# First rows of a pre-norm attention layer: prologue by halves, with identity transposes on TensorE ahead of it

### Which function is being tuned?

```python
def layer(x, W_Q, W_K, W_V, W_O, b_Q, b_K, b_V, b_O, ffn):      # x: 4 x 1024 x 256, 16 heads of 128
    n = layernorm(x)
    q, k, v = (einsum("bpd,hde->bphe", n, W) + b for W, b in ((W_Q, b_Q), (W_K, b_K), (W_V, b_V)))
    q, k = rotary(q), rotary(k)
    s = einsum("bqhd,bkhd->bhqk", q, k) / sqrt(128)
    s = where(causal, s, 0)
    w = sign(s) * exp(abs(s) - max(abs(s)))
    a = w / (sum(abs(w)) + 1e-6)
    x = x + einsum("bqhd,hdm->bqm", einsum("bkhd,bhqk->bqhd", v, a), W_O) + b_O
    n = layernorm(x)
    return x + down(silu(gate(n)) * up(n))                      # gate, up, down: dequantized integers, 704 wide
```

### What was edited?

The rows come in as two transfers with a semaphore each, and the first half is normalized, transposed and split before the second is touched. Weight chunks 2 and 3 are staged in the accumulator, which is not in use yet, instead of waiting for the ring. The first projections and values need only the first half; the second half's transposes go through two other banks after them. Orders in the queues of TensorE, ScalarE and VectorE change. TensorE runs 16 and then 6 transposes of the identity into a bank that is overwritten later. ScalarE runs one Exp on two columns ahead of time.

```diff
wqkv_in = [sem(f"wqkv_in{k}") for k in range(2)]
         wo_in = [sem(f"wo_in{k}") for k in range(2)]
         bias_in = [sem(f"bias_in{k}") for k in range(2)]
+        x_first = sem("x_first")
         x_in = sem("x_in")
+        ws_first = [sem(f"ws_first{k}") for k in range(2)]
         acc_in = [sem(f"acc_in{p}") for p in range(4)]
         mid_out = [sem(f"mid_out{p}") for p in range(4)]
         res_in = [sem(f"res_in{h}") for h in range(HALVES - 2)]
...
         CONSTS, FW_CONSTS = 4, 2
         LN1_BANKS = (zp[:, :], mb[:, :])
+        LN1_LATER = (tp[:, 0, :], tp[:, 1, :])
         def w_target(ring, chunk, part):
             if chunk == W_CHUNKS - 1:
                 return wo[:, ring, part].rearrange("p h n -> p (h n)")
             return wqkv[:, ring, part].rearrange("p k m n -> p (k m n)")[:, W_CHUNK * chunk:W_CHUNK * (chunk + 1)]
+
+        def w_staged(n, ring):
+
+            if WS_RING <= n < W_CHUNKS:
+                return acc[:, 2 * (n - WS_RING):2 * (n - WS_RING) + 2, :].rearrange("p t d -> p (t d)")
+            return w_stage[:, ring, :]
         def w_split_at(slot):
...
             def load_weights(n, m, chunk, ring):
                 at, size = W_CHUNK * chunk, W_CHUNK
-                sp.wait_ge(ws_lo, n + 1)
+                first = WS_RING <= n < W_CHUNKS
+                if not first:
+                    sp.wait_ge(ws_lo, n + 1)
                 src = w_attn[m:m + 1, :, at:at + size] if isinstance(m, int) else w_attn[bass.ds(m, 1), :, at:at + size]
                 take_waits(sp)
-                sp.dma_start(w_stage[:, ring, :], src.rearrange("a p n -> (a p) n")).then_inc(ws_in[ring], 16)
+                sp.dma_start(w_staged(n, ring), src.rearrange("a p n -> (a p) n"))\
+                    .then_inc(ws_first[ring] if first else ws_in[ring], 16)
             def one(tensor, m):
                 part = tensor[m:m + 1, :, :] if isinstance(m, int) else tensor[bass.ds(m, 1), :, :]
...
                 sp.dma_start(bias_sb[:, ring, :], src.rearrange("a p n -> (a p) n")).then_inc(bias_in[ring], 16)
-            sp.dma_start(xn[:, :, :], x[0, :, :].rearrange("(t p) d -> p t d", p=P)).then_inc(x_in, 16)
+            def first_rows(half):
+                return xn[:, 4 * half:4 * half + 4, :], x[0, HALF * half:HALF * (half + 1), :].rearrange("(t p) d -> p t d", p=P)
+
+            sp.dma_start(*first_rows(0)).then_inc(x_first, 16)
+            for n in range(WS_RING):
+                first_load(n)
             sp.dma_start(id_sb[:, :], ident).then_inc(ident_in, 16)
+            first_load(WS_RING)
             load_biases(0, 0)
-            for chunk in range(WS_RING):
-                load_weights(chunk, 0, chunk, chunk)
+            sp.dma_start(*first_rows(1)).then_inc(x_in, 16)
             for dst, src in ((cos_t[:, :], rope_cos), (sin_t[:, :], rope_sin), (bo_sb[:, :], bo), (mask_sb[:, :], mask)):
                 sp.dma_start(dst, src).then_inc(const_in, 16)
+            first_load(WS_RING + 1)
             load_biases(1, 1)
-            for n in range(WS_RING, W_CHUNKS + 1):
-                first_load(n)
+            first_load(W_CHUNKS)
             def one_batch(tensor, b):
                 return tensor[b:b + 1, :, :] if isinstance(b, int) else tensor[bass.ds(b, 1), :, :]
...
                         last.then_inc(dn_ready, 1)
             pe.wait_ge(ident_in, 16)
-            norm_transposes(0, range(2 * KD), xn, LN1_BANKS)
-            pe.wait_ge(lt_lo, 2 * KD + TP_RING)
+            def keep_running(n):
+                for _ in range(n):
+                    nc.tensor.transpose(first_qk_bank(3)[:, 0:P], id_sb[:, :], id_sb[:, :])
+
+            keep_running(16)
+            norm_transposes(0, range(KD), xn, LN1_BANKS)
+            keep_running(6)
+            pe.wait_ge(lt_lo, KD + TP_RING)
             wait_qkv(0, 0, False)
             for c in range(2):
                 project_qk(c, 0, 0, c, first_qk_bank(c))
             for unit in range(2):
                 project_v(unit, 0, unit, first_v_bank(unit))
+            norm_transposes(0, range(KD, 2 * KD), xn, LN1_LATER)
+            pe.wait_ge(lt_lo, 2 * KD + TP_RING)
             for c in range(2, 4):
                 project_qk(c, 0, 0, c, first_qk_bank(c))
+            for tile in range(2):
+                pe.wait_ge(raw_ready, 2 * tile + 1)
+                scores(tile, 0)
             for unit in range(2, 4):
                 pe.wait_ge(vraw_ready, unit - 1)
                 project_v(unit, 0, unit, first_v_bank(unit))
-            for tile in range(2):
-                pe.wait_ge(raw_ready, 2 * tile + 2)
-                scores(tile, 0)
             bank_user[0] = (vraw_ready, 4)
             for s in range(FIRST_SLOT):
                 slot(s, 0, False, False)
...
                 last.then_inc(v_hi, 1)
             def weights_high(n, loads, pair_ring, chunk, ring):
-                act.wait_ge(ws_in[ring], loads * 16)
-                copy(w_target(pair_ring, chunk, 0), w_stage[:, ring, :]).then_inc(ws_hi, 1)
+                if WS_RING <= n < W_CHUNKS:
+                    act.wait_ge(ws_first[ring], 16)
+                else:
+                    act.wait_ge(ws_in[ring], 16 * (loads if n < WS_RING else loads - 1))
+                copy(w_target(pair_ring, chunk, 0), w_staged(n, ring)).then_inc(ws_hi, 1)
             def first_weights(n):
                 weights_high(n, n // WS_RING + 1, n // W_CHUNKS, n % W_CHUNKS, n % WS_RING)
...
                     act.wait_ge(lt_ready, ln * (2 * KD) + n + 1)
                     copy(xt[:, 0, k, HALF * half:HALF * (half + 1)], banks[n % 2]).then_inc(lt_hi, 1)
-            for half in range(2):
-                norm_root(half, half)
+            norm_root(0, 0)
             first_weights(0)
-            norm_high(0, range(0, 2), LN1_BANKS)
-            for n in range(1, W_CHUNKS - 1):
-                first_weights(n)
-            norm_high(0, range(2, 4), LN1_BANKS)
+            first_weights(1)
+            norm_high(0, (0,), LN1_BANKS)
+            first_weights(2)
+            norm_high(0, (1,), LN1_BANKS)
+            norm_root(1, 1)
+            act.wait_ge(ident_in, 16)
+            nc.scalar.activation(root_part[:, 0:2], id_sb[:, 0:2], ACT.Exp)
             first_weights(W_CHUNKS - 1)
             act.wait_ge(const_in, 16 * CONSTS)
             for c in range(2):
-                v_high(c, 0, c, mb)
                 qk_high(c, c, 0)
+            norm_high(0, range(2, 4), LN1_LATER)
+            v_high(0, 0, 0, mb)
+            v_high(1, 0, 1, mb)
             for tile in range(2):
                 signs(tile, 0)
+            qk_high(2, 2, 0)
             v_high(2, 0, 2, mb)
-            qk_high(2, 2, 0)
             qk_high(3, 3, 0)
             v_high(3, 0, 3, mb)
             for s in range(FIRST_SLOT):
...
             def weights_low(n, pair_ring, chunk, ring):
                 dve.wait_ge(ws_hi, n + 1)
-                low(w_target(pair_ring, chunk, 1), w_stage[:, ring, :], w_target(pair_ring, chunk, 0)).then_inc(ws_lo, 1)
+                low(w_target(pair_ring, chunk, 1), w_staged(n, ring), w_target(pair_ring, chunk, 0)).then_inc(ws_lo, 1)
             def first_weights(n):
                 weights_low(n, n // W_CHUNKS, n % W_CHUNKS, n % WS_RING)
...
                 nc.vector.scalar_tensor_tensor(dst[1], fw_stage[n][:, 0:src.shape[1]].bitcast(I32), ZERO_POINT,
                                                dst[0].bitcast(F32), ALU.subtract, ALU.subtract).then_inc(fw_lo, 1)
-            dve.wait_ge(x_in, 16)
-            for half in range(2):
-                norm_stats(half, half, half_of(xn, half))
-            for half in range(2):
-                norm_scale(half, half, half_of(xn, half), half_of(xn, half))
-
-            first_weights(0)
-            norm_low(0, range(0, 2), LN1_BANKS)
-            for n in range(1, W_CHUNKS - 1):
-                first_weights(n)
-            norm_low(0, range(2, 4), LN1_BANKS)
-            dve.wait_ge(const_in, 16 * CONSTS)
-
             def first_v_bias(unit):
                 v_bias(unit, 0, unit, first_v_bank(unit), False)
...
             def first_v_low(unit):
                 v_low(unit, 0, unit, mb)
+            dve.wait_ge(x_first, 16)
+            norm_stats(0, 0, half_of(xn, 0))
+            norm_scale(0, 0, half_of(xn, 0), half_of(xn, 0))
+            first_weights(0)
+            first_weights(1)
+            norm_low(0, (0,), LN1_BANKS)
+            first_weights(2)
+            norm_low(0, (1,), LN1_BANKS)
+            dve.wait_ge(x_in, 16)
+            norm_stats(1, 1, half_of(xn, 1))
+            dve.wait_ge(const_in, 16 * CONSTS)
             dve.wait_ge(bias_in[0], 16)
             first_rotate_parts(0)
             first_rotate_parts(1)
+            norm_scale(1, 1, half_of(xn, 1), half_of(xn, 1))
             first_v_bias(0)
-            first_rotate_parts(2)
+            norm_low(0, range(2, 4), LN1_LATER)
             first_weights(W_CHUNKS - 1)
             first_v_low(0)
             first_v_bias(1)
```

(7 more changed lines are left out.)

### What does the profiler show before the change?

How to read it: one execution, slowest core, us unless ns; L and a number is a source line. 1 busy time by engine, 2 the same in 40 slices (tenths; PEclk the granted TensorE clock), 3 DMA queues, 4 the chain that set the end, 5 groups by cost and what they waited for, 6 DMA issues and landing times.

```text
span 2128.5 us, 42729 instructions
## 1 busy us (share of the span) xinstructions
PE 2061.4 (97%) x13968; PEld 1881.4 (88%) x13968; DVE 1760.5 (83%) x4674; ACT 1725.4 (81%) x4013; POOL 1613.0 (76%) x1845
## 2 busy tenths in 40 slices
PE   5999999999999999999999999999999999999998
PEld 4898888888999999998999999989989999988887
DVE  5888888888888888888889888888888888886643
ACT  2888888888888889888888888888888888994332
POOL 2888788878888888887888888878888888872332
PEclk9999999999999999999999999999999999999999
DMA  5433222333422232223322222224222222221000
GB/s 162 122 92 98 88 85 68 97 107 92 127 78 78 78 83 78 81 58 96 108 73 78 83 83 78 78 78 137 70 58 78 82 69 78 50 65 50 21 21 30
DMA packets 76827, 172.15 MB, mean 81 GB/s; under 512 B 11456, under 2 KB 28224, under 8 KB 72512
## 3 DMA queue, kind: packets, MB, share of 16 engines
q1 hardware_dynamic: 76608, 169.43, 27.7%
HBM read 78.16 MB, written 24.12 MB: 48 GB/s over the span
## 4 chain that ended last, share of the span: by engine, by line
PE 75%; DVE 10%; POOL 6%; ACT 4%; issue 3%; DMA 2%; SPq 0%; DVEq 0%; ACTq 0%; POOLq 0%
PE sc L594 26%; PE zp L594 21%; PE mb L594 13%; PE tp L658 9%; PE tp L594 3%; DVE e_sb L1204 2%; PE zp L674 2%; POOL e_sb L1437 2%; POOL swp L1425 2%; POOL qk L1430 1%; DMA swp<-raw 1%; DVE raw L1173 1%; DVE acc L1227 1%; ACT sg L884 1%; DVE part L1175 1%
## 5 line engine op out<-in xcount | busy, mean ns | idle before, releaser
L1437 POOL TENSOR_TENSOR e_sb<-e_sb,sg 128x128 f32<-128x128 f32 (+7 forms) x512 | 667.0, 1303 | 139.6 <-ACT e_sb L890 139.6
L594 PE MATMUL sc<-qk 128*128 128x512 f32 (+2 forms) x2112 | 503.3, 366 | 7.0 <-DVE neg_max L1210 6.9
L890 ACT ACTIVATE e_sb<-e_sb,neg_max 128x128 f32<-128x128 f32 (+7 forms) x512 | 403.1, 787 | 29.0 <-DVE neg_max L1210 28.9
L594 PE MATMUL zp<-wt,v_sb 128*128 128x256 f32 x3072 | 412.0, 284 | 10.8 <-DVE acc L1227 10.7
L594 PEld LDWEIGHTS zp<-wt,v_sb 128*128 128x128 f32 x3072 | 394.6, 191 | 24.7 <-issue 14.4
L594 PE MATMUL mb<-xt,wqkv 128*128 128x512 f32 x1512 | 398.5, 399 | 2.7 <-DVE part L1175 2.0
L1204 DVE CUSTOM_DVE_ANT_0 e_sb<-sc,sg 128x128 f32<-128x128 f32 (+7 forms) x512 | 383.0, 748 | 19.0 <-POOL sg L1418 18.1
L594 PEld LDWEIGHTS sc<-qk 128*128 128x128 f32 x2112 | 346.9, 190 | 47.1 <-DVE neg_max L1210 10.5
L856 ACT ACTIVATE wt<-tp 128x128 fp32r<-128x128 f32 (+2 forms) x768 | 338.0, 459 | 45.9 <-PE tp L658 40.3
L1039 DVE TENSOR_TENSOR wt<-tp,wt 128x128 fp32r<-128x128 f32 (+2 forms) x768 | 363.9, 501 | 10.5 <-ACT wt L856 10.2
L1418 POOL TENSOR_TENSOR sg<-sg,mask_sb 128x128 bf16<-128x128 bf16 x512 | 226.5, 442 | 183.6 <-ACT sg L884 179.1
(11 more groups left out here) (105 smaller groups left out, 2913.1 us busy)
## 6 DMA issues: line engine op xcount, KB each, us to landing
swp<-raw SPq DMA_DIRECT2D x512, 128.0 KB, 2.3
wqkv<-wqkv_kept SPq DMA_DIRECT2D x24, 1536.0 KB, 6.8
wqkv_kept<-wqkv SPq DMA_DIRECT2D x8, 1536.0 KB, 5.5
wo<-wo_kept SPq DMA_DIRECT2D x24, 512.0 KB, 3.3
w_stage<-w_attn SPq DMA_DIRECT2D x32, 256.0 KB, 3.2
bias_sb<-biases SPq DMA_DIRECT2D x32, 130.0 KB, 2.3
xn<-x SPq DMA_DIRECT2D x4, 1024.0 KB, 6.2
wo_kept<-wo SPq DMA_DIRECT2D x8, 512.0 KB, 7.0
```

The lines of the kernel that those rows point to most:

```text
L594: last = nc.tensor.matmul(dst, stat[a], mov[c], start=start and n == 0, stop=stop and n == 2, skip_group_check=not check)
L890: nc.scalar.activation(e, e, ACT.Exp, bias=neg_max[:, tile % TILES:tile % TILES + 1]).then_inc(exp_ready, 1)
L1437: nc.gpsimd.tensor_tensor(e, e, sg_tile(tile), ALU.mult).then_inc(w_ready, 1)
```

### How fast was the old version?

| | before |
|---|---|
| median of three runs | 2128.38 us (2126.72 to 2133.02) |
| the profiled execution | 2130.55 us |
| its span | 2128.5 us |
| TensorE matmul (PE) busy | 2061.4 us, 97% |
| VectorE (DVE) busy | 1760.5 us, 83% |
| ScalarE (ACT) busy | 1725.4 us, 81% |
| GpSimd (POOL) busy | 1613.0 us, 76% |

### What was predicted before the run?

TensorE, busy 97% of the span, bounds the kernel after a prologue of mutual waits. An earlier first projection plus net 7 to 9 us put the maximum near 31.5 us instead of 45.91: forecast 2114 us, range 2108 to 2120.

### What happened to the run time?

New time over old: 0.9956, so close to no change.

The changed kernel takes 2119.37 us (median of six runs, 2116.78 to 2121.6), against 2128.46 us before (six runs, 2125.36 to 2133.02). The ratio is 0.9956 with a 95% interval of 0.9942 to 0.9969: 9 us or 0.4% faster. The profiled execution took 2119.29 us, with a span of 2117.4 us; that of before took 2130.55 us, about 2 us above its median, so that differences of the two traces can read a little large.

A forecast was written before the change was run, and what follows sets the result against it.

The forecast's parts named there:

- The prologue alone matters, and its shift travels to the end: The change acts only in the prologue before about 64 us; the piece at 63.95 us comes earlier and the rest moves along.
- First projection near 14.5 us: Instead of 20.17 us: 5.6 us leave the chain, the first half lands 1 us earlier, identity transposes may cost 1 to 2.
- hold the real ones up by 1 to 2 us: Before the first projection, 16 identity transposes start only once the identity lands behind two weight chunks, delaying real transposes 1 to 2 us.
- Twelve projections in 2.9 us instead of 5.49: First 512-column projections on TensorE: 2.6 us go if idle transposes keep the engine at the faster rate.
- Net 7 to 9 us between the first projection and the first maximum: Gain on that 25.7 us stretch after putting back second-half work, bringing the first negated maximum near 31.5 us instead of 45.91.
- 5.8 of value units: Before the first scores, two value units no longer stand ahead: 5.8 us won, the first 2.90 us, the second taken as equal.
- 3 of copies: Before the first maximum, copies of queries and keys go ahead of those of the values: 3 us won.
- 4 of put-back work: Between first projection and maximum, the second half's statistics, scaling, transposes and splits return, some 4 us of them exposed.
- The pipeline fills behind the maximum as before: After the first negated maximum, the fill was to take as long as before, with no loss booked.
- Longer VectorE queue and staging as the way to a slower kernel: In the fill, delayed rotations and later weights lose the gain and a little more: 2136 us; slower had chance 0.05.

### Why was the prediction right in its direction and too large in its sum?

The main cause of the measured gain is that the first head's chain starts and runs earlier, because only half the rows have to be normalized ahead of the first projections and because the first scores no longer wait for the last two value units; a faster TensorE clock helps. With the halves, the scores' place and the identity transposes undone together and everything else of the change kept, the kernel took 2127.86 us, a ratio to before of 1.0001 (0.9992 to 1.0011), where the whole change gives 0.9956 (0.9942 to 0.9969). The normalization by halves is the largest in the traces: with it alone undone the ratio was 0.9987 (0.9978 to 0.9996), and the weight transposes of query tile 7, which end the first head, came 5.32 us later. Of these up to 1.9 us are a slower clock, and part is a wait of 2.46 us for the second half's rows, which the new order of transfers brings. With the scores alone put back behind the values the ratio was 0.9979 (0.9970 to 0.9988), so that the times do not separate the two. With the identity transposes alone left out it was 0.9958, no different in time, though the trace shows 2.05 us at the end of the first head. What staging the weights in the accumulator and the transfers by halves give by themselves was not tried; without the three parts they gave nothing that the times show.

The forecast of 2114 us stood for 14.4 us of gain. The medians gave 9.1, just inside the range of 2108 to 2120 us. The first projection came 0.8 us earlier than forecast; the way from there to the first maximum gained 2.3 us less, the fill gave back 2.2 us that were not forecast, and 1.7 us lie between the traces and the medians. So the direction and the place of the gain were right, and the range was met only narrowly.

Point by point:

- **The prologue alone matters, and its shift travels to the end: held.** The piece forecast to move, five weight transposes on TensorE, came at 53.12 us instead of 63.95, 10.83 us earlier, and the first store of a finished batch still stood 12.8 us earlier (511.7 against 524.5 us). The medians differ by 9.1 us; the traced execution of before was 2 us above its median.
- **First projection near 14.5 us: came at 13.65.** The forecast gain of 5.7 us was 6.5. The identity transposes were to hold the real ones up by 1 to 2 us; they did by 0.97 us (10.44 against 9.47 us without them), and gave half of it back, since four transposes then took 0.60 us instead of 1.09; the first projection came 0.48 us later for them.
- **Twelve projections in 2.9 us instead of 5.49: came at 3.02.** The step from slow to fast fits the clock's two levels, 1.2 and 2.4 GHz: 458 and 252 ns for a matmul of 512 columns, waits between them included. The Trainium skill, "TensorE: Matmul & The Clock Gate", Part 1, has the clock start at half rate and go to full rate with activity. By that rule, the traces agree: 5.49 us behind idle time, 3.02 us behind transposes nobody reads. Yet the 2.6 us booked for it were not all on the path, because VectorE was busy with the second half's statistics meanwhile and turned to the first rotation at 15.92 us: without the identity transposes the way from the first projection to the first maximum took 21.18 us instead of 19.30, so that they gave 1.9 us there.
- **Net 7 to 9 us between the first projection and the first maximum: measured 6.4.** From projection to maximum took 25.74 us before and 19.30 after. The forecast terms (2.6 us of clock, 5.8 of value units and 3 of copies won, 4 of put-back work lost) add up to 7.4 us, and the forecast maximum of 31.5 us contained 8.7. Until VectorE has ended its last rotation product the new order needs as long from the first projection as the old one (30.36 - 13.65 = 16.7 us against 36.51 - 20.17 = 16.3), where the clock and the put-back work were to make it 1.4 us longer. So the put-back work did not weigh more than forecast. The gain comes behind it, where the value units stood: 2.6 us to the maximum instead of 9.4, which is 6.8 us won where value units and copies were to give 8.8. Together these two terms were too large. Counted from the end of that rotation product the first scores do start 7.8 us earlier, at 41.92 us on TensorE before and at 28.02 us after:

```profile
41.92 0.63 PE L643 MATMUL sc<-swp 128*128 128x128 f32 x2
```

```profile
28.02 0.38 PE L660 MATMUL sc<-swp 128*128 128x128 f32 x2
...
30.75 1.28 POOL L1457 TENSOR_TENSOR swp<-swp,part 128x512 f32<-128x512 f32 x1 [5.70 <-DMA swp<-raw]
...
31.99 0.81 POOL L1450 TENSOR_TENSOR sg<-sg,mask_sb 128x128 bf16<-128x128 bf16 x2
```

But from there to the maximum takes 4.93 us instead of 3.99. ScalarE has the sign of the first scores at 28.77 us, and GpSimd masks it only at 31.99, because its addition for a later chunk stands ahead in its queue and waits for a swap. The order of the copies was not undone alone; with the three parts undone together and the copies of the first half's queries and keys still ahead, the way from projection to maximum took 26.52 us, no less than before.

- **The pipeline fills behind the maximum as before: this step failed.** From the first maximum to the four weight transposes of query tile 3, in the fill, took 14.01 us before and takes 16.17 us after, so 2.16 us of the gain went back. These are pieces of the changed kernel's chain of waits in that stretch:

```profile
...
33.03 0.77 DVE v_rows L1216 x2
...
33.82 0.64 ACT v_sb L881
...
34.48 1.65 DVE v_sb L1071
...
36.22 0.77 DVE v_rows L1216 x2
...
38.42 0.61 DVE wqkv L1071
...
39.11 4.61 DMA w_stage<-w_attn
...
44.95 0.91 POOL e_sb L1469
...
```

The biases and splits of value units 2 and 3, which stood ahead of the maximum before, now stand behind it and hold back the second maximum, the next weight split and with it the chunk that it frees: the chunk is asked for 6.16 us behind the maximum instead of 4.79. It is then in ScalarE 4.62 us after its issue instead of 3.09. From there to the four transposes takes 5.39 us instead of 6.13, so 1.37 and 1.53 us are lost and 0.74 won back. With the scores put back behind the values the same stretch took 13.34 us, and the chunk was there after 3.06 us. With the stores of the split weights alone moved behind the fill the chunk was in ScalarE 3.06 us after its issue, so that these stores are what delays it, by themselves or through the accumulator's loads queued behind them; but it was asked for 0.78 us later and the four transposes gained only 0.77 us. How much of the stretch is clock was not separated. The stretch also holds a gain: before the change ScalarE loads a table for its first Exp there (1.28 us, at 48.69 us), and the early Exp moves that to 16.16 us; it was not tried alone.

- **Longer VectorE queue and staging as the way to a slower kernel: did not come.** A later weight chunk does collide with the weight stores, at 4.62 us instead of 3.06 to 3.09 from issue to ScalarE's copy, but that cost a part of the gain only; with the stores moved it took 3.06 us.

What stays open is the exact share of the scores' order: the trace with the scores put back says 1.2 to 3.2 us, the timed runs 4.9.

### What carries over to other kernels?

In a prologue where every engine waits for another, count the work that must be done ahead of the first instruction of the bounding engine, and cut that in half before anything is tuned: with that alone undone 0.13% of the 0.44% was left here, while keeping TensorE awake with matmuls that nobody reads gave 2 us at the end of the first head and nothing that the timed runs could tell. Work taken from ahead of a landmark is not gone; look for where it stands afterwards, since part of the gain is given back there. A bulk store moved out of the way of one small transfer came into the way of another here.

### What did the runs show of the hardware that was not expected?

The granted clock of a stretch did not tell the rate of the prologue's first matmuls. These are windows of the kernel before (first) and after: start:end and length in us, busy us with instructions of PE, PEld (weight loads), DVE, ACT and POOL, granted clock as a share of full speed, DMA share and GB/s.

```profile
20.00:25.00 5.00, 4.83 (x11) 3.80 (x12) 1.53 (x3) 0.11 (x1) 0.00 (x0) 1.00 0.16 50
```

```profile
10.00:15.00 5.00, 3.48 (x24) 3.02 (x23) 3.77 (x8) 1.60 (x3) 0.00 (x0) 1.00 0.72 258
15.00:20.00 5.00, 2.97 (x19) 2.34 (x18) 4.82 (x14) 2.21 (x4) 0.24 (x1) 1.00 0.41 100
...
35.00:40.00 5.00, 2.97 (x8) 2.07 (x9) 3.52 (x9) 3.28 (x8) 3.53 (x5) 0.76 0.99 305
```

Both kernels read 1.00 at their first twelve projections, which took 5.49 us before and 3.02 us after: in this prologue the durations have to be read. Later the column and the durations agree: in the stretch at 0.76 six projections took 2.47 us, against 1.53 us for the next six.

A swap of 128 KB, which lands 2.3 us after its issue as a rule, took 9.29 us when 4 MB of stores had been issued ahead of it. The Trainium skill, "DMA: Bandwidth & Descriptors", Queues, rings and completion order, says that each DMA engine takes the descriptors of one ring in the order in which they were queued. By that rule the swap waits for what was issued ahead of it from the same engine, and the trace with the later stores agrees, at 9.29 us. What stands ahead may not be all: in the same trace a swap issued at 30.18 us, behind a weight chunk of 256 KB and just ahead of four accumulator loads of 256 KB, took 4.45 us.

VectorE and GpSimd held each other up on tiles in SBUF. In the changed kernel the value split at 34.48 us took 1.65 us on VectorE, where splits of this size take 0.68 to 0.69 us: GpSimd's addition ran from 34.31 to 35.57 us, and the split ended 0.55 us behind it. With the identity transposes left out, and with the normalization whole, it took 1.37 and 1.55 us and ended 0.56 and 0.55 us behind that addition. The kernel before has a like wait at 48.18 us (1.29 us instead of 0.43 for 256 columns), so it does not explain the 2.16 us.

The same prologue also varies from one execution to another: in the run with the scores put back the identity landed 0.4 us later and the first projection began 0.96 us later than in the changed kernel, with nothing changed ahead of it, so that a mark of one trace is good to about 1 us.
